# Layer 2 and 3 scores in float32r parts, VectorE remainders, stacks read in pieces

### What is the reference?

```python
def head_layer(x):                      # layers 0 and 1; layer 1 adds xn in place of x, and b_qkv
    xn = group_norm(x) * scale + bias   # 16 or 32 groups
    q, k, v = split((xn @ w_qkv).reshape(b, 1024, 8, 48))
    attn = softmax(einsum('bhqd,bhkd->bhqk', q, k) * 16 ** -0.5)
    return x + einsum('bhqk,bhkd->bhqd', attn, v) @ w_out + b_out

def full_layer(x):                      # layer 2 (layer_norm) and layer 3 (group_norm)
    hn = norm(x)
    q, k, v = hn @ Wq + bq, hn @ Wk + bk, hn @ Wv + bv
    attn = softmax(einsum('bqc,bkc->bqk', q, k) * 128 ** -0.5)
    return x + (einsum('bqk,bkc->bqc', attn, v) @ Wp + bp)
```

### What was edited?

- Queries and keys of layers 2 and 3 are kept as two float32r parts each, as in the head layers, and the full scores are three products (high by high, high by low, low by high) in place of one float32 product. The factor FULL_SCALE goes into the query weights.
- For every projected half of q or k, in all layers, ScalarE writes only the high part from PSUM; VectorE takes the remainder from the same bank (a new item `rest`). Before, in the head layers, ScalarE wrote a whole copy and the high part and GpSimd subtracted.
- The stacks are read back in pieces: k by the two pairs of heads, q by the two halves of the queries, each with a semaphore of its own. The DRAM scratch of k has another order of axes. Reads are issued later after their projection.
- Image loads are issued more slots ahead of their use; chunks of image 2 of layer 0 and of layer 3 move by some slots. A full beat weighs 1.1 and not 1.6 when the tiles are spread over the beats.
- Projections and output chunks that stand in full beats use a `work` bank in place of a `pairs` bank.
- `v_heads` takes 17 columns a head and not 32; `o_turn`, `o_inv`, `oT` and `shift_parts` have one buffer and not two.

```diff
-TAKEN_BY_ACT = ("in", "up", "back", "q", "k", "v")
+TAKEN_BY_ACT = ("in", "up", "back", "v")
...
+        self.narrow = {c for b, (kind, _) in enumerate(self.beats) if kind == "full"
+                       for c in self.extra.get(b, []) if c[0] == "chunk" and c[1] in HALVES}
         self.order = self.first()
         for b in range(len(self.beats)):
             self.order += self.beat(b)
         m = self.full_tiles // 2 - 1
         self.order += self.full_values(2 * m + 1) + [("y", m)]
+        self.place_remainders()
         self.count()
+    def in_pairs(self, item):
+        return (item[0] in ("pair", "scores", "turn") or
+                item[0] == "chunk" and item[1] not in NO_BANK + SMALL and item not in self.narrow)
+    def in_work(self, item):
+        return (item[0] in ("tile", "shift") or item[0] == "chunk" and item[1] not in NO_BANK and
+                not self.in_pairs(item))
+    def place_remainders(self):
+        for n in reversed(range(len(self.order))):
+            item = self.order[n]
+            if item[0] != "chunk" or item[1] not in SPLIT:
+                continue
+            at, pairs, works = n + 1, 0, 0
+            while at < len(self.order) and self.order[at][0] not in ("tile", "write", "values", "rest"):
+                pairs += self.in_pairs(self.order[at])
+                works += self.in_work(self.order[at])
+                if pairs == 2 or works == WORK_BANKS:
+                    break
+                at += 1
+            else:
+                at += at < len(self.order) and self.order[at][0] == "tile"
+            self.order.insert(at, ("rest", *item[1:]))
     def put(self, beat, *items):
...
                 self.put(at[n] + 1, ("write", g, c))
-                if c % 2:
-                    self.put(at[n] + 2, ("read", g, n[0]))
+                for piece in {"k1": ("k0",), "q0": ("q0",), "q1": ("k1", "q1")}.get(n, ()):
+                    self.put(at[n] + 4, ("read", g, piece))
             self.available[g] = at["q1"]
...
-                at = h(g0 - 2, {2: 16, 3: 23, 4: 18}.get(i, 14))
-                put(at - 3, ("load", i))
+                at = h(g0 - 2, {2: 24, 3: 23, 4: 18}.get(i, 14))
+                put(at - (12 if i == 2 else 5), ("load", i))
...
-                at = h(2 * i + 6, 1 if 2 * i + 6 == 14 else 13)
+                at = h(6, 13) if i == 0 else h(2 * i + 6, 13)
...
-    FULL_BEAT_WEIGHT = 1.6
+    FULL_BEAT_WEIGHT = 1.1
...
-            if kind in ("tile", "shift") or kind == "chunk" and item[1] in SMALL:
+            if self.in_work(item):
                 bank = n % WORK_BANKS
                 n += 1
                 self.bank[item], self.before[item] = bank, held.get(bank)
                 held[bank] = item
-            elif kind in ("pair", "scores", "turn") or kind == "chunk" and item[1] not in NO_BANK:
+            elif self.in_pairs(item):
...
-        q_full = sb("q_full", [P, 2, TOKENS])
-        k_full = sb("k_full", [P, 2, TOKENS])
+        q_full = sb("q_full", [P, 2, PARTS, TOKENS], F32R)
+        k_full = sb("k_full", [P, 2, PARTS, TOKENS], F32R)
         v_full = sb("v_full", [P, 2, KT, CHANNELS])
-        whole = sb("whole", [P, 2, HALF])
         parts = sb("parts", [P, PARTS_RING, PARTS, HALF], F32R)
         q_stack = sb("q_stack", [P, 2 * HEAD_PAIRS * TOKENS], F32R)
         k_stack = sb("k_stack", [P, 2 * HEAD_PAIRS * TOKENS], F32R)
-        v_heads = sb("v_heads", [P, 2, KT, HEADS, 2 * HD])
+        v_heads = sb("v_heads", [P, 2, KT, HEADS * (HD + 1) + HD - 1])
         probs = sb("probs", [P, PROB_RING, GROUP, HALF])
-        o_turn = sb("o_turn", [P, 2, HALF // 32, 32])
-        o_inv = sb("o_inv", [P, 2, HALF // 32])
+        o_turn = sb("o_turn", [P, HALF // 32, 32])
+        o_inv = sb("o_inv", [P, HALF // 32])
         o_both = sb("o_both", [P, 2, HALF // 32, 32])
-        oT = sb("oT", [P, TOKENS])
+        oT = sb("oT", [P, HALF])
         part_max = sb("part_max", [P, 2, TILES])
         neg_max = sb("neg_max", [P, 2, TILES // 2])
-        shift_parts = sb("shift_parts", [TILES // 2, 2, SHIFT, P], F32R)
+        shift_parts = sb("shift_parts", [TILES // 2, SHIFT, P], F32R)
...
-        ks = k_stack[:, :].rearrange("p (i a h t) -> p i a h t", i=2, a=2, h=HEAD_PAIRS)
+        ks = k_stack[:, :].rearrange("p (i h a t) -> p i a h t", i=2, a=2, h=HEAD_PAIRS)
...
-        scratch = {n: nc.dram_tensor(f"{n}_scratch", [len(Q_PART), HD, 2, HEADS, HALF], F32, kind="Internal").ap()
-                   for n in "qk"}
+        k_scratch = nc.dram_tensor("k_scratch", [len(K_PART), HD, HEADS, 2, HALF], F32, kind="Internal").ap()
+        q_scratch = nc.dram_tensor("q_scratch", [len(Q_PART), HD, 2, HEADS, HALF], F32, kind="Internal").ap()
...
+        def parts_of(name, layer, i):
+            if layer < LAYERS_WITH_HEADS:
+                both = parts[:, (4 * plan.head_index[layer, i] + SPLIT.index(name)) % PARTS_RING, :, :]
+            else:
+                to = q_full if name[0] == "q" else k_full
+                both = to[:, plan.full_index[layer, i] % 2, :, columns_of(half_of(name))]
+            return both[:, 0, :], both[:, 1, :]
+        def bias_of(name, layer):
+            return qbias[:, layer:layer + 1] if name[0] == "q" else vec_of(layer, 3)
...
+                def read(g, piece):
+                    n, at = piece[0], half_of(piece)
+                    first = 0 if n == "k" else 2
                     if g == 0:
                         sp.wait_ge(ones_ready if n == "k" else zeros_ready, 2)
                     if g >= 2:
                         sp.wait_ge(pair_full, 2 * STAGE_SLOTS * (g - 1))
                     for c in range(4 * g + first, 4 * g + first + 2):
-                        sp.wait_ge(parts_out[c % PARTS_RING], 48 * (c // PARTS_RING + 1))
+                        if n == "k" or c % 2 == at:
+                            sp.wait_ge(parts_out[c % PARTS_RING], 48 * (c // PARTS_RING + 1))
+                    some = slice(HEAD_PAIRS // 2 * at, HEAD_PAIRS // 2 * (at + 1))
                     for half in range(2):
-                        rows = to[ROWS * half:ROWS * half + STACK, g % 2, :, :, :].rearrange("r a m t -> r (a m) t")
-                        heads = scratch[n].rearrange("b r a (m h) t -> h (b r) (a m) t", h=2)
-                        sp.dma_start(rows.bitcast(F32), heads[half]).then_inc(stacked[n], 16)
+                        part = slice(ROWS * half, ROWS * half + STACK)
+                        if n == "k":
+                            rows = ks[part, g % 2, :, some, :].rearrange("r a m t -> r m (a t)")
+                            heads = k_scratch.rearrange("b r (m h) a t -> h (b r) m (a t)", h=2)[half, :, some, :]
+                        else:
+                            rows = qs[part, g % 2, at, :, :]
+                            heads = q_scratch.rearrange("b r a (m h) t -> h a (b r) m t", h=2)[half, at]
+                        sp.dma_start(rows.bitcast(F32), heads).then_inc(stacked[piece], 16)
...
-                def split(g, c):
-                    n = 4 * g + c
-                    pool.wait_ge(*taken(SPLIT[c], *HEAD_STAGES[g]))
-                    nc.gpsimd.tensor_tensor(parts[:, n % PARTS_RING, 1, :], whole[:, n % 2, :],
-                                            parts[:, n % PARTS_RING, 0, :].bitcast(F32), ALU.subtract
-                                            ).then_inc(parts_ready, 1)
...
-                        bias, scale = vec_of(layer, 3), 1.0
-                        if kind == "q":
-                            bias = qbias[:, layer:layer + 1]
-                            scale = 1.0 if layer < LAYERS_WITH_HEADS else FULL_SCALE
                         if layer < LAYERS_WITH_HEADS:
                             n = 4 * plan.head_index[layer, i] + SPLIT.index(name)
-                            if n >= 2:
-                                act.wait_ge(parts_ready, n - 1)
                             if n >= PARTS_RING:
                                 act.wait_ge(parts_out[n % PARTS_RING], 48 * (n // PARTS_RING))
-                            nc.scalar.activation(whole[:, n % 2, :], bank, ACT.Identity, bias=bias, scale=scale)
-                            to = parts[:, n % PARTS_RING, 0, :]
-                        else:
-                            to = (q_full if kind == "q" else k_full)[:, plan.full_index[layer, i] % 2, columns_of(half)]
-                        last = nc.scalar.activation(to, bank, ACT.Identity, bias=bias, scale=scale)
+                        nc.scalar.activation(parts_of(name, layer, i)[0], bank, ACT.Identity,
+                                             bias=bias_of(name, layer)).then_inc(upper_ready, 1)
+                        return
...
-                    if r >= 2:
-                        act.wait_ge(shift_in[r % 2], 16 * SHIFTS * (r // 2))
-                    nc.scalar.copy(shift_parts[:, r % 2, 0, :], bank_of(("shift", r))[0:TILES // 2, 0:P]
+                    if r > 0:
```

(81 more changed lines are left out.)

33 lines of the change are left out of this document (18 added, 15 removed).

### What did one profiled run look like?

One profiled execution on the slowest core, in us unless ns is written; L12 is line 12 of the kernel. 1 busy time (PEld: TensorE's weight loads), 2 busy tenths in 40 slices (PEclk: granted clock), 3 DMA queues, 4 the chain that ended last, 5 costly groups with the idle time before them and its releaser, 6 DMA issues.

```text
span 2516.3 us, 33719 instructions
## 1 busy us (share of the span) xinstructions
PE 2308.1 (92%) x13042; PEld 1117.5 (44%) x13042; DVE 1718.7 (68%) x3219; ACT 1519.8 (60%) x1785; POOL 199.6 (8%) x182
## 2 busy tenths in 40 slices
PE   3879799999999999999999999999999997999999
PEld 2323233333443346433464335533365333644777
DVE  3779589788778767676777776776667854762332
ACT  1356566666567764687547774487645884476554
POOL 3000010100010101010010100001000010000000
PEclk7699899999999999999999999999999998999999
DMA  4220431404040404004040311304031031000000
GB/s 128 58 57 20 91 76 27 101 12 100 1 101 10 101 1 101 18 27 76 16 90 14 74 29 44 67 10 101 1 77 34 2 74 28 6 5 1 5 5 18
DMA packets 60334, 113.72 MB, mean 45 GB/s; under 512 B 5264, under 2 KB 8080, under 8 KB 60048
## 3 DMA queue, kind: packets, MB, share of 16 engines
q1 hardware_dynamic: 60176, 111.58, 20.2%
HBM read 55.98 MB, written 54.53 MB: 44 GB/s over the span
## 4 chain that ended last, share of the span: by engine, by line
PE 71%; DVE 15%; ACT 5%; DMA 4%; issue 3%; SPq 1%; POOL 0%; ACTq 0%; DVEq 0%; POOLq 0%
PE work L1138 16%; PE outs L1189 15%; DVE part_max L950 10%; PE pairs L1202 9%; PE outs L1223 9%; PE pairs L1166 7%; PE pairs L1115 5%; PE pairs L1066 5%; ACT probs L835 3%; PE pairs L1111 2%; DMA q_stack<-shift_parts 1%; DVE stats L880 1%; DVE neg_max L975 1%; PE pairs L1120 1%; DMA k_scratch<-parts 1%
## 5 line engine op out<-in xcount | busy, mean ns | idle before, releaser
L950 DVE TENSOR_REDUCE part_max<-work 128x1 f32<-128x512 f32 x2048 | 1300.0, 681 | 470.9 <-PE work L1138 468.4
L835 ACT ACTIVATE probs<-pairs 128x1024 f32<-128x1024 f32 x1024 | 1016.1, 1023 | 423.8 <-PE pairs L1166 409.7
L1138 PE MATMUL work<-k_stack,q_stack 62*128 62x512 f32 x2048 | 773.9, 475 | 64.9 <-DVE part_max L950 36.3
L1166 PE MATMUL pairs<-q_stack,k_stack 64*128 64x512 f32 x2048 | 611.8, 449 | 37.8 <-DMA q_stack<-shift_parts 26.7
L1138 PEld LDWEIGHTS work<-k_stack,q_stack 62*128 62x128 f32 x2048 | 321.6, 190 | 692.8 <-DVE part_max L950 566.3
L1189 PE MATMUL outs<-probs,v_heads 128*32 128x512 f32 x4096 | 561.4, 621 | 0.0
L842 ACT ACTIVATE probs<-pairs,neg_max 128x1024 f32<-128x1024 f32 x128 | 142.8, 1115 | 324.1 <-DVE neg_max L975 324.1
L1166 PEld LDWEIGHTS pairs<-q_stack,k_stack 64*128 64x128 f32 x2048 | 266.7, 189 | 107.1 <-ACT probs L835 61.0
L975 DVE TENSOR_REDUCE neg_max<-pairs 128x1 f32<-128x1024 f32 x128 | 156.6, 1223 | 184.0 <-PE pairs L1202 183.3
L1223 PEld LDWEIGHTS outs<-v_full,probs 128*128 128x128 f32 x2048 | 247.0, 192 | 70.3 <-issue 66.6
L1223 PE MATMUL outs<-v_full,probs 128*128 128x128 f32 x2048 | 252.9, 276 | 9.5 <-issue 9.5
(11 more groups left out here) (90 smaller groups left out, 908.4 us busy)
## 6 DMA issues: line engine op xcount, KB each, us to landing
k_scratch<-parts SPq DMA_DIRECT2D x96, 256.0 KB
k_stack<-k_scratch SPq DMA_DIRECT2D x32, 768.0 KB, 10.5
q_scratch<-parts SPq DMA_DIRECT2D x96, 256.0 KB
q_stack<-q_scratch SPq DMA_DIRECT2D x32, 768.0 KB, 10.2
q_stack<-shift_parts SPq DMA_DIRECT2D x256, 4.0 KB
tmp<-x SPq DMA_DIRECT2D x7, 512.0 KB, 3.5
out<-y SPq DMA_DIRECT2D x14, 256.0 KB, 2.0
w<-weights SPq DMA_DIRECT2D x1, 1152.0 KB, 6.5
```

The costliest lines, as they stand in the source:

```text
L835: nc.scalar.activation(probs[:, plan.prob[u], 2 * n:2 * n + 2, :], pairs[:, plan.half["pair", t], :, :], ACT.Exp, scale=HEAD_SCALE).then_i ...
L950: nc.vector.tensor_reduce(part_max[:, r % 2, column:column + 1], bank_of(("tile", r, n)), AX_X, ALU.max, negate=True).then_inc(tile_max, 1)
L1138: nc.tensor.matmul(bank_of(("tile", r, n)), qs[rows, i, a, heads, P * t:P * (t + 1)], ks[rows, i, keys, heads, :], start=True, stop=True). ...
L1166: last = nc.tensor.matmul(pairs[:, plan.half["pair", t], half, :], ks[rows, i, key // QT, first + n, P * (key % QT):P * (key % QT + 1)], q ...
```

### How long did it take before?

| what | value |
|---|---|
| median of 3 runs | 2514.67 us (2514.51 to 2517.45) |
| the profiled execution's own time | 2518.1 us |
| its span | 2516.3 us |
| mean granted clock of TensorE | 0.964 |
| PE busy | 2308.1 us (92%) |
| DVE busy | 1718.7 us (68%) |
| ACT busy | 1519.8 us (60%) |
| POOL busy | 199.6 us (8%) |
| chain that ended last | PE 71%, DVE 15%, ACT 5%, DMA 4%, issue 3% |

### What did the forecast say?

Head stages were taken as nearly full on TensorE and VectorE, late full tiles as paced by TensorE. 2514.7 - 54 (scores) - 12.6 (image) - 12 (shift waits) + 15 (remainders) gives about 2451 us, range 2412 to 2490.

### Faster or slower?

The edit saved 3.9% of the run time.

The changed kernel takes 2419.99 us (median of four runs, 2416.01 to 2423.89) against 2515.25 us, a ratio of 0.9608 (95% interval 0.9587 to 0.9629). That is 95 us less, where 64 were forecast; the time lies inside the range of 2412 to 2490.

What follows compares the result with a forecast made beforehand.

Steps and rivals of the forecast that it cites:

- The shorter score block is on the path: Full tiles: six float32r matmuls (about 1.4 us) replace four fp32 passes, saving 0.4 us on 128 tiles, about 54 us.
- The image wait vanishes: TensorE's 12.6 us wait for an image should end, as it is loaded one slot earlier and used eight later.
- The shift waits fall by 10 to 15 us because stacks are read in smaller pieces: TensorE's three waits for the shift DMA, 26.7 us, were to fall by 10 to 15; the sum takes 12.
- Moving tiles from full to head beats comes out even: Fewer tiles in full beats and more in head beats were counted as even, with no term in the sum.
- The remainders cost about 15 us, mostly in the crowded early stages: 128 VectorE remainders, about 95 us: room in late stages, 15 us charged for early stages and full tiles with delayed maximum.
- The other side: Full tiles bound by scores, maximum and exponential: saving lost, remainders on VectorE's chain, 15 us loss, 2530 us; slower 0.06.

### Why was the prediction right in direction and too small in size?

The change made the kernel 95 us faster, 2515.25 to 2419.99 us, and the forecast was 64 us. The main cause is that TensorE waits less and that its full scores are shorter, in four parts. Measured by undoing or doing one at a time, the new order of the DMA issues gave 36 us, the float32r scores 32, the banks of the projections in full beats 23 and the tiles moved out of full beats 18; the trace shows 13 more in the opening. Each figure but the last is uncertain by 7 to 9 us, so which of the first two is the larger is open. These are 122 us, and the other head stages took some back. The parts were not measured to be additive. By an estimate from the executions, 15 to 22 us of the whole come with a higher granted clock (0.977 at the median, 0.966 before); the forecast had no term for it. What raised the clock wasn't tested by itself; with the DMA issues moved alone it rose as well, from 0.967 to 0.974.

- **The shorter score block is on the path (right, too large).** The forecast took a float32r matmul over all rows from one over 64 rows (0.40 us recorded, less a tail of 0.17) and six of them as 1.4 us, and charged a saving of 0.42 us on 128 tiles, 54 us. The block went from 1.82 to 1.49 us, 0.33 less, which is 42 us. With plain float32 scores put back alone the kernel took 32 us more, and 39 by the execution at the changed kernel's clock; the 40 tiles of the last phase lost 12.4. The term was mis-sized: 54 us forecast, 32 to 39 measured.
- **The image wait vanishes (right).** TensorE's 12.6 us for the late image are gone.
- **The shift waits fall by 10 to 15 us because stacks are read in smaller pieces (wrong cause, too small).** With whole stacks still, and only the reads issued two slots later and the loads and the start of image 2 placed anew, the kernel before became 36 us faster. TensorE's wait for the shift DMA fell there from 26.7 to 8.5 us and the image wait went. The step that failed is "as stacks are read in smaller pieces": 18.2 of the 25.0 us by which this wait fell in the changed kernel (to 1.7 us) came without any pieces. Whether the pieces gave the other 6.8 us was not isolated; a start on the first of them gave nothing to the total, since waiting for all pieces before the first tile left the time at 0.9616 of before, beside 0.9608. What counted is that one engine issues these DMAs in order. A read that waits for its own writes (201.7 us in all at the q reads before, 25.7 after) holds shift DMAs behind it; in stage 14 of the kernel before their data was ready 11.7 us before they went out. I had read the wait at TensorE, and not what the issuing engine waited for ahead of it.
- **Moving tiles from full to head beats comes out even (wrong).** With the old weight of a full beat put back alone the kernel took 18 us more. A tile cost 0.36 us in a full phase (0.20 of it TensorE's work, 0.16 idling) and 0.24 us in a head stage, and 91 of them moved; that makes 11 of the 18 us, and the rest was not placed.
- **The banks were not in the sum (missed).** With the chunks of full beats put back into the pairs banks alone the kernel took 23 us more. The exponential's, transposes' and scores' ring then has one more user: TensorE's waits for the exponential rise from 3.7 to 16.2 us, and those of the full scores for a remainder from 2.2 to 11.0. The 15.4 us of such waits in the kernel before were on its page.
- **The opening was not in the sum either.** It became 12.9 us shorter. The start on half of the stacks is 3.6 us of that.
- **The remainders cost about 15 us, mostly in the crowded early stages (size about right, place in part).** Cut from 0.75 to 0.28 us each, they gave 12.9 us back, so all of a remainder costs at least that. At a like clock 1.8 us of it lie in stage 2, and about 1.6 in stage 3 (113.0 us beside 114.6, both at full clock); how the rest is spread is blurred by the clock. In four of the later head stages the first remainder is free: with the old weight put back, and so the tiles where they were before, stages 7, 9, 11 and 13 took 93.0, 93.0, 93.1 and 89.1 us with it, and in the kernel before 93.0, 92.9, 92.8 and 88.8 without it. A likely reason, argued and not shown, is that it took the place of ScalarE's second pass over the same bank (0.69 us for the whole copy and 0.68 for the high part before, 0.69 and 0.75 for the remainder after), so the bank is held about as long. Made twice, the remainders cost 88 us, some of it with a lower clock; in these same stages, at full clock, the second one cost 0.68 us each, nearly its whole length.
- **The other side, a full tile bound by its loop of maximum and exponential (did not happen).** The saving in the score block came through by four fifths or more, 0.27 to 0.31 us of 0.33 us a tile. The sum given for this side doesn't come out either: 95 us of remainders less 25 us of shorter waits leave 70 us of loss, about 2585 us, and not 15 us and 2530.

So the range held the time in part by luck, because the misses partly cancelled: 15 to 22 us too much for the scores, and too little or nothing for the DMA issues, the banks, the tiles, the opening and the clock.

### What carries over to other kernels?

When TensorE waits for a DMA, look at what the issuing engine itself waited for before that DMA: a wait of its own at a read-back can hold ready transfers behind it, and moving the reads by two slots, with loads moved as well, was worth 36 us here, as much as a faster form of the scores. Ask of a scratch bank who holds it and for how long, not only whose busy time grows: in some stages here a remainder in place of an equal hold was free, and the same one added on top cost nearly its full length. A load that may run in two kinds of stage should be priced in each, since 91 small matmuls were worth 18 us by their place alone. When two traces of one kernel differ by some us in a stage, compare the granted clock of that stage first: here one stage took 119.2 us at 0.94 and 114.6 us at 1.00.

### What was not expected of the hardware?

- Six float32r matmuls over 128 rows and 512 columns run at 0.25 us each in a block, a little over the 0.22 us worked out from the 64-row ones. The weight loads of 0.19 us each lie inside the block, 1.23 us for six.
- 95 us more of VectorE's work raised the time by 88 us while VectorE was busy for only 75% of the span, so its idle share said nothing of what a further operation would cost at those places.
- Executions of one kernel spread by 21 us (2509.29 to 2530.77 us) with the mean granted clock at 0.970 and 0.960. The clock fell to the lower of its two levels (0.5, which is 1.2 GHz) in short stretches that lay elsewhere from one kernel to the next.
